# One bias row, moved from TensorE products to VectorE additions, in the expert stage of a fused graph layer and expert network

## The chip, the cores and the metric

The kernel runs on one core of one Trainium2 chip. The metric is the device time of one execution in microseconds (us): 2392.05 us is the median of three runs of the kernel before (2391.73 to 2393.15). All times of single instructions come from one profiled execution.

## The reference, cut to what matters

12,500 nodes with 256 features each, 200,000 weighted edges, eight experts with 512 hidden columns. In order:

```
x1  = x + segment_sum(support[src] * weight, dst) + b      # support = layernorm(x) @ W
xn  = layernorm(x1)
logits = mean(xn) @ Wr + br                               # one routing for all rows
(e0, e1), (w0, w1) = two experts and their weights        # softmax, load limit, top 2, softmax
y_e = gelu(xn @ W1[e] + b1[e]) @ W2[e] + b2[e]
out = x1 + layernorm(w0*y_e0 + w1*y_e1 + xn) * gamma + beta
```

The routing is known only once every row of `xn` is known. The change concerns the row `B2 = w0*b2[e0] + w1*b2[e1]`, the same for all nodes, which is added to each row ahead of the last layer norm.

## The kernel before, in words

**Tiles, groups and stages.** The nodes lie in 98 tiles of 128 rows, and these in 25 groups: group 0 has two tiles, the others four. While the edges are summed up (the first 1980 us or so), TensorE also computes all eight experts for groups 0 to 7 and keeps them in memory, since their routing isn't known yet. The other 17 groups, 8 to 24, which the code calls `post[0]` to `post[16]`, are computed in the last part, when the two experts are chosen. The change touches only this last part, from about 1985 us on.

**One stage of the last part.** TensorE runs over `k` (group) and, inside, over `i`, the eight blocks of 128 hidden columns (two experts with four each). At every step it computes `up(k+1, i)` (the hidden block of the next group: six products of 512 columns, lines 1548, 1551 and 1558) and then `down(k, i)` (twelve products of 256 columns, line 1579), each fp32 product being made of three products of split numbers (high by high, high by low, low by high). `down` collects its sums in PSUM banks 0 to 3: two banks, so four tiles of 256 columns, for each group, two groups in turn. At the end of `down(k, 7)` two more products of 512 columns (line 1584) add the row `B2`: a matrix of ones by `B2r`, in which the row stands split in two numbers, so that the sum over partitions gives `B2` on each row. Group 24 has its own order at the end: first two tiles, then one, then one, with its bias products at lines 1612 and 1617.

**What the other engines do in a stage.** ScalarE evaluates gelu for each hidden block twice, once as fp32 (`Ht`, line 908, four buffers) and once rounded (`Hhi`, line 911); `normal2` (line 842) makes the normalized rows `XN` of a group (three buffers) at step 6 of the stage before they are used (of groups 0 to 7 at step 4). VectorE subtracts the two (`low_h`, line 1229, giving `Hlo`) at each step. In between it has the work on finished groups: `total` adds the sums in PSUM to `XN`, giving `Z` (line 1246), and takes mean and variance (lines 1254 to 1260); `give` applies them with gamma and the residual row (lines 1267 and 1272). For groups 0 to 7, `total` weighs the two kept expert results instead (lines 1249 and 1251). GpSimd adds beta to the residual rows (line 607), takes the root of the variances (line 612), and adds `B2` to `XN` for groups 0 to 7 (line 605). The queue of SyncE stores results and loads the residual rows of the fourth group ahead (`XL`, four buffers).

**What sets the order.** Each engine's instructions stand in program order, written out by hand; semaphores with fixed counts hold the engines together. `up(k, i)` may write its PSUM bank when `Hhi` of four blocks before is done; ScalarE may write a buffer of `Ht` when VectorE has subtracted the block four before; `down(k, 0)` may start when `total` of group `k-2` has read the sums; `normal2` waits for its `XL` and for the `total` of three groups before. VectorE does, at stage `k`: `total` of group `k-2` at steps 0 and 1, the split of the next rows at step 2 (line 1139), `give` at steps 3 and 4, and in the stages with one of groups 0 to 7 also its `total` at steps 2 and 5 and its `give` at step 7. These stages are 2, 3, 5, 7, 9, 11, 13 and 15. After stage 16 come the four parts of `finish` (lines 1288 to 1311), for groups 23 and 24, with nothing else left to do on VectorE.

Of the kernel before, what the change touches and what calls it, by code (L numbers as in the profile page):

```python
# [113 lines left out]
def gnn_ffn(nc, x, dflat, srct, dstt, wt, W, b, Wr, br, W1, b1t, W2, b2, gamma, beta, cst, iota_e, evt, out):  # L114
# [13 lines left out]
    with ctx:  # L128
# [122 lines left out]
        B2h, B2l, B2t, B2r = late("B2h", [P, D], f32r), late("B2l", [P, D], f32r), late("B2t", [P, D]), late("B2r", [P, 2, D], f32r)  # L251
# [34 lines left out]
        assert len(pre_of) == AHEAD and max(pre_of) <= len(post) - 4  # L286
# [10 lines left out]
        s_xn, s_xb, s_xp = sem("act_xn"), sem("pool_xn"), sem("pool_x1")  # L297
# [326 lines left out]
        def _(e):  # L624
# [289 lines left out]
            for k in range(len(post) + 1):  # L914
                for i in range(HID):
                    if k < len(post):
                        hidden(k, i)
                    if k == 0 and i in (2, 3):
                        high_w2(i - 2)
                    if i == 1 and 1 <= k and k + 1 < len(post):  # L920
                        high(k + 1)
                    if i == 1 and k == 1 or i == 4 and k - 1 in pre_of:
                        normal2(n)
                        n += 1
                    if i == 6 and 1 <= k < len(post):
                        normal2(n)
                        n += 1
# [7 lines left out]
        def _(e):  # L935
# [267 lines left out]
            def bias_rows():  # L1203
                e.wait_ge(b2_in, 32)
                e.tensor_scalar(B2[:, :], b2s[:, 0, :], r1[:, 13:14], None, ALU.mult).then_inc(s_b2, 1)
                e.wait_ge(s_b2, 1)
                e.scalar_tensor_tensor(out=B2[:, :], in0=b2s[:, 1, :], scalar=r1[:, 14:15], in1=B2[:, :], op0=ALU.mult, op1=ALU.add).then_inc(s_b2, 1)
                e.wait_ge(s_b2, 2)
                e.tensor_copy(B2h[:, :], B2[:, :]).then_inc(s_b2, 1)
                e.wait_ge(s_b2, 3)  # L1210
                e.tensor_tensor(out=B2l[:, :], in0=B2[:, :], in1=B2h[:, :].bitcast(f32), op=ALU.subtract).then_inc(s_b2, 1)
                e.wait_ge(s_b2, 4)
                e.tensor_scalar(B2t[:, :], B2l[:, :].bitcast(f32), ident[:, 1:2], None, ALU.mult).then_inc(s_b2, 1)
                e.wait_ge(s_b2, 5)
                for c in range(2):
                    e.scalar_tensor_tensor(out=B2r[:, c, :], in0=B2h[:, :].bitcast(f32), scalar=ident[:, 0:1], in1=B2t[:, :], op0=ALU.mult, op1=ALU.add).then_inc(s_b2, 1)
# [13 lines left out]

            def total(n, k, some):
                g = order[n]
                m = len(tiles(g))
                for q in range(m)[some]:
                    if q == 0:
                        if g >= AHEAD:
                            e.wait_ge(s_xn, n + 1)
                        else:
                            e.wait_ge(s_xb, g + 1)
                        if n >= 3:  # L1240
                            e.wait_ge(out_st[n % 3], 16 * (n // 3))
                        if n >= 3 and order[n - 3] == 0:
                            e.wait_ge(out_last, 16)
                    if g >= AHEAD:
                        e.wait_ge(s_pdn, HID * (k + 1))
                        e.tensor_tensor(out=Z[:, n % 3, q, :], in0=ps[:, 2 * (k % 2) + q // 2, q % 2 * D:(q % 2 + 1) * D], in1=XN[:, n % 3, q, :], op=ALU.add).then_inc(s_z, 1)
                    else:
                        e.wait_ge(yp_in[g % 2], 32 * (g // 2 + 1))
                        e.scalar_tensor_tensor(out=Z[:, n % 3, q, :], in0=YP[g % 2][:, 0, q, :], scalar=r1[:, 13:14], in1=XN[:, n % 3, q, :], op0=ALU.mult, op1=ALU.add).then_inc(s_zy, 1)
                        e.wait_ge(s_zy, tiles(g)[0] + q + 1)  # L1250
                        e.scalar_tensor_tensor(out=Z[:, n % 3, q, :], in0=YP[g % 2][:, 1, q, :], scalar=r1[:, 14:15], in1=Z[:, n % 3, q, :], op0=ALU.mult, op1=ALU.add).then_inc(s_z, 1)
                for q in range(m)[some]:
                    e.wait_ge(s_z, first_of[n] + q + 1)
# [25 lines left out]
            def finish(j):  # L1279
                n, some = PARTS[j]  # L1280
                k, qs = len(post) - 2 + (n == NG - 1), range(some.start, some.stop)
                for q in qs:
                    if q == 0:
                        e.wait_ge(s_xn, n + 1)
# [28 lines left out]
            for k in range(len(post)):  # L1313
                n = place[post[k - 2]] if k >= 2 else None
                two = k - 2 in pre_of
                for i in range(HID):
# [5 lines left out]
                    if k == 0 and i == 7:  # L1322
                        bias_rows()
                    if k >= 2 and i == 0:
# [11 lines left out]
                    if two and i == 7:  # L1336
                        give(n + 1, slice(0, 4))
            for j in range(len(PARTS)):
                finish(j)

        @block.tensor
        def _(e):
# [222 lines left out]
            def down(k, i):  # L1565
# [9 lines left out]
                for q in range(m):  # L1575
                    rows = slice((m - 1 - q) * P, (m - q) * P)
                    acc = ps[:, 2 * (k % 2) + q // 2, q % 2 * D:(q % 2 + 1) * D]
                    for a, (hp, wp) in enumerate(((Hhi, W2h), (Hhi, W2l), (Hlo, W2h))):
                        ins = e.matmul(acc, hp[:, h, rows], wp[:, x_, f, :], start=(i == 0 and q % 2 == 0 and a == 0), stop=False, skip_group_check=True)  # L1579
# [14 lines left out]
            def products(acc, k, i, q, start):  # L1594
                x_, f, h = i // 4, i % 4, k % 2 * HID + i
                rows = slice((GT - 1 - q) * P, (GT - q) * P)
                for a, (hp, wp) in enumerate(((Hhi, W2h), (Hhi, W2l), (Hlo, W2h))):
                    ins = e.matmul(acc, hp[:, h, rows], wp[:, x_, f, :], start=(start and a == 0), stop=False, skip_group_check=True)
# [8 lines left out]
            for i in range(HID):  # L1607
# [3 lines left out]
                if i == HID - 1:  # L1611
                    ins = e.matmul(ps[:, 2 * (k % 2), :], ones_r[:, :], B2r[:, :, :].rearrange("p c d -> p (c d)"), start=False, stop=True, skip_group_check=True)
                ins.then_inc(s_pdn, 1)
            for q, acc in ((2, ps[:, 2 * (k % 2) + 1, 0:D]), (3, ps[:, 4, 0:D])):
                for i in range(HID):
                    products(acc, k, i, q, i == 0)
                e.matmul(acc, ones_r[:, :], B2r[:, 0, :], start=False, stop=True, skip_group_check=True).then_inc(s_pdn, 1)
# [39 lines left out]
```

## Time and profile before

| what | value |
|---|---|
| median of three runs | 2392.05 us |
| the profiled execution's own time | 2392.49 us |
| its span, first to last instruction | 2390.7 us |
| granted TensorE clock, mean | 0.985 of full speed |
| TensorE busy | 2216.3 us, 93% of the span |
| VectorE busy | 1024.2 us, 43% |
| ScalarE busy | 1193.5 us, 50% |
| GpSimd busy | 1597.0 us, 67% |

The span is the time between the first and the last instruction; the execution's own time has 1.8 us more around it. The busy shares are means over two very different parts: the sum over the edges, in which GpSimd issues the gathers and VectorE has little to do, and the last part, in which VectorE is busy most of the time and GpSimd little. A share of the whole span therefore says nothing of the stage that the change touches; that stage has to be cut out.

### The profile page before, as it was taken

How to read it: one execution, taken by the hardware profiler on the slowest of the kernel's cores; microseconds unless marked ns; L12 is line 12 of the kernel's file. 1: busy time of each engine (PE TensorE's matmuls, PEld its weight loads, DVE VectorE, ACT ScalarE, POOL GpSimd, SP SyncE). 2: the span in 40 equal slices, each digit the busy share in tenths (PEclk: the TensorE clock that was granted, in tenths of full speed). 3: DMA queues.
4: the chain of work that ended last, by engine and by line, in shares of the span. 5: the costliest groups of instructions: out<-in, count | busy, mean ns of one | idle time of the engine just before them, and what ended most of it. 6: DMA issues, size and time to landing. Idle time of an engine off the chain costs nothing.

```text
span 2390.7 us, 41711 instructions
## 1 busy us (share of the span) xinstructions
PE 2216.3 (93%) x9984; PEld 1740.0 (73%) x9985; DVE 1024.2 (43%) x2972; ACT 1193.5 (50%) x3203; POOL 1597.0 (67%) x1626
## 2 busy tenths in 40 slices
PE   2488899999999999999999999999999999999998
PEld 1366777776776777777777777767776777999998
DVE  7893223232232222233223323222222245898888
ACT  3577667665565555545534433322314116665664
POOL 6777777777777777777777777777777771332231
PEclk9999999999999999999999999999999999999999
DMA  9855667665665555656556555655565554333321
GB/s 372 329 168 158 204 201 246 182 191 182 186 183 179 182 178 169 192 178 185 186 176 192 186 184 178 196 157 180 181 198 158 184 162 128 118 115 107 133 89 54
DMA packets 226740, 425.79 MB, mean 178 GB/s; under 512 B 36675, under 2 KB 134774, under 8 KB 226600
## 3 DMA queue, kind: packets, MB, share of 16 engines
q0 software_dynamic: 75008, 204.90, 28.5%
q1 hardware_dynamic: 151160, 217.12, 27.7%
q10 hardware_dynamic: 432, 2.40, 0.3%
q14 instruction: 113, 0.93, 0.1%
q8 instruction: 27, 0.44, 0.1%
HBM read 341.53 MB, written 82.75 MB: 177 GB/s over the span
## 4 chain that ended last, share of the span: by engine, by line
PE 85%; ACT 6%; issue 3%; DVE 3%; DMA 2%; POOL 1%; ACTq 0%; DVEq 0%; SPq 0%; POOLq 0%
PE ps L1444 25%; PE ps L1427 18%; PE ps L1416 17%; PE ps L1579 8%; PE ps L1395 3%; PE ps L1548 3%; PE ps L1558 3%; PE ps L1551 3%; PE ps L1406 2%; PE ps L1407 1%; PE ps L1391 1%; DVE OH L1087 1%; ACT zv L710 1%; PE ps L1400 1%; ACT L704 1%
## 5 line engine op out<-in xcount | busy, mean ns | idle before, releaser
L588 POOL DMA_INDIRECT G<-xr_d,SRC x1467 | 1392.3, 949 | 446.9 <-issue 291.9
L1087 DVE TENSOR_SCALAR OH<-CST,DL,WR 128x128 f32<-128x128 f32 x1563 | 564.5, 369 | 1277.6 <-PE ps L1444 1076.2
L1444 PE MATMUL ps<-G,OH 128*128 x3126 | 737.4, 389 | 82.2 <-DVE OH L1087 61.6
L1444 PEld LDWEIGHTS ps<-G,OH 128*128 128x128 f32 x3126 | 596.9, 194 | 224.8 <-issue 146.6
L1427 PE MATMUL ps<-W2u,H 128*128 128x256 f32 x1920 | 432.2, 384 | 6.2 <-issue 5.9
L1416 PE MATMUL ps<-YU,W1u 128*128 128x512 f32 (+1 forms) x1024 | 425.5, 568 | 9.5 <-ACT H L783 8.4
L1427 PEld LDWEIGHTS ps<-W2u,H 128*128 128x128 f32 x1920 | 365.4, 192 | 67.7 <-issue 19.2
L1416 PEld LDWEIGHTS ps<-YU,W1u 128*128 128x128 f32 x1024 | 195.0, 191 | 205.6 <-issue 184.4
L791 ACT ACTIVATE YE<-ps 128x512 f32<-128x512 f32 (+1 forms) x128 | 72.6, 569 | 444.9 <-PE ps L1427 444.6
L783 ACT ACTIVATE H<-ps,b1a 128x512 f32<-128x512 f32 (+1 forms) x256 | 168.5, 660 | 225.2 <-PE ps L1416 224.9
L668 ACT ACTIVATE OHX<-OHT,WR 128x128 f32<-128x128 f32 x194 | 67.4, 394 | 212.3 <-PE ps L1444 209.4
L612 POOL TENSOR_TENSOR ZR<-ZV,mhalf 128x4 f32<-128x4 f32 (+1 forms) x23 | 29.5, 1283 | 199.2 <-DVE ZV L1260 199.2
L908 ACT ACTIVATE Ht<-ps,b1s 128x512 f32<-128x512 f32 x136 | 93.5, 688 | 135.6 <-PE ps L1558 130.7
L1229 DVE TENSOR_TENSOR Hlo<-Ht,Hhi 128x512 fp32r<-128x512 f32 x136 | 125.3, 929 | 51.4 <-ACT Hhi L911 50.8
L1579 PE MATMUL ps<-W2h,Hlo 128*128 128x256 f32 x512 | 145.1, 283 | 0.0
L1579 PE MATMUL ps<-W2l,Hhi 128*128 128x256 f32 x512 | 145.0, 283 | 0.0
L1579 PE MATMUL ps<-W2h,Hhi 128*128 128x256 f32 x512 | 144.4, 282 | 0.0
L588 POOL DMA_INDIRECT G<-in_x,SRC x96 | 93.0, 968 | 43.5 <-issue 25.6
L1395 PE MATMUL ps<-Wsb,AT 128*128 128x256 f32 x416 | 108.1, 383 | 0.7 <-ACT ps L690 0.7
L1579 PEld LDWEIGHTS ps<-W2h,Hhi 128*128 128x128 f32 x512 | 97.9, 191 | 5.4
L1579 PEld LDWEIGHTS ps<-W2l,Hhi 128*128 128x128 f32 x512 | 97.9, 191 | 5.0
L1579 PEld LDWEIGHTS ps<-W2h,Hlo 128*128 128x128 f32 x512 | 97.9, 191 | 0.0
(230 smaller groups left out, 2374.5 us busy)
## 6 DMA issues: line engine op xcount, KB each, us to landing
W1u<-in_W SPq DMA_DIRECT2D x64, 512.0 KB
W2u<-in_W SPq DMA_DIRECT2D x64, 512.0 KB
y_d<-YE SPq DMA_DIRECT2D x56, 512.0 KB, 5.4
G<-xr_d,SRC POOLq DMA_INDIRECT x1467
x_d<-X SPq DMA_DIRECT2D x98, 128.0 KB
yt_d<-YT SPq DMA_DIRECT2D x98, 128.0 KB, 3.2
XR<-in_x SPq DMA_DIRECT2D x97, 128.0 KB, 3.1
XL<-x_d SPq DMA_DIRECT2D x24, 512.0 KB, 4.7
```

What stands on the lines that cost most here:

```text
L588: e.indirect_dma_start(out=G[0:rows(s), held(s), :], out_offset=None, in_=x if s < FRESH else xr_d, in_offset=bass.IndirectOffsetOnAxis(ap ...
L783: e.activation(H[:, i, 0:w], ps[:, UP[i % 2], 0:w], ACT.Gelu, bias=b1a[:, u % E, i:i + 1]).then_inc(s_gelu, 1)
L791: e.activation(YE[:, u % 2, p * w:(p + 1) * w], ps[:, DN[p], 0:w], ACT.Copy).then_inc(s_ye, 1)
L908: e.activation(Ht[:, i % HB, 0:w], ps[:, 4 + i % HB, 0:w], ACT.Gelu, bias=b1s[:, i // 4, i % 4:i % 4 + 1]).then_inc(s_ht, 1)
L1087: e.tensor_scalar(OH[:, s % OHR, :], iota, DL[:, s:s + 1], WR[:, s + 1:s + 2], ALU.is_equal, ALU.mult).then_inc(s_oh, 1)
L1229: e.tensor_tensor(out=Hlo[:, h, 0:w], in0=Ht[:, i % HB, 0:w], in1=Hhi[:, h, 0:w].bitcast(f32), op=ALU.subtract).then_inc(s_hlo, 1)
L1395: e.matmul(ps[:, XB, 0:D], AT[:, c * P:(c + 1) * P], Wsb[:, c, :], start=False, stop=True, skip_group_check=True)
L1416: ins = e.matmul(ps[:, UP[i % 2], 0:m * P], W1u[:, c, i * P:(i + 1) * P], YU[:, c, 0:m * P], start=(c == 0), stop=(c == 1))
L1427: ins = e.matmul(ps[:, DN[p], h * D:(h + 1) * D], H[:, i, j * P:(j + 1) * P], W2u[:, i, :], start=(h == 0 and i == 0), stop=(i == 3), skip ...
L1444: e.matmul(ps[:, 0, 0:D], OH[:, r, :], Gf[:, bass.ds(g + r * D, D)], start=False, stop=True, skip_group_check=True).then_inc(s_main, 1)
L1548: e.matmul(ps[:, 4 + i % HB, 0:w], W1h[:, x_, c, f], YTh[:, k % 2, c, 0:w], start=(c == 0), stop=False)
L1579: ins = e.matmul(acc, hp[:, h, rows], wp[:, x_, f, :], start=(i == 0 and q % 2 == 0 and a == 0), stop=False, skip_group_check=True)
```

## The change: what it does

The products at lines 1584, 1612 and 1617 go, and with them the four tiles that held the split row and the five lines that filled them. Instead VectorE adds `B2` to `XN` in place, one instruction over the four tiles of a group, ahead of `total`. Two such additions stand in each even stage from 4 on (at step 0, and at step 5), where no group of 0 to 7 is handled; the first two stand in stage 1, the last at step 6 of stage 16. `total` sums and weighs two tiles with one instruction; `finish` still takes one tile at a time. ScalarE makes the last group's `XN` at step 3 of stage 16 rather than at step 6.

```diff
@@ ScalarE
-                    if i == 6 and 1 <= k < len(post):
+                    if i == (3 if k == len(post) - 1 else 6) and 1 <= k < len(post):
                         normal2(n)
@@ VectorE
-                e.wait_ge(s_b2, 2)
-                e.tensor_copy(B2h[:, :], B2[:, :]).then_inc(s_b2, 1)
...
-                for c in range(2):
-                    e.scalar_tensor_tensor(out=B2r[:, c, :], in0=B2h[:, :].bitcast(f32), scalar=ident[:, 0:1], in1=B2t[:, :], op0=ALU.mult, op1=ALU.add).then_inc(s_b2, 1)
+            def bias(k):
+                n, m = place[post[k]], len(tiles(post[k]))
+                e.wait_ge(s_xn, n + 1)
+                e.wait_ge(s_b2, 2)
+                e.tensor_tensor(out=XN[:, n % 3, 0:m, :], in0=XN[:, n % 3, 0:m, :], in1=B2[:, :].unsqueeze(1).to_broadcast([P, m, D]), op=ALU.add).then_inc(s_xc, 1)
@@ total
-                for q in range(m)[some]:
+                for q in range(m)[some][::2]:
...
+                    z, xn = Z[:, n % 3, q:q + 2, :], XN[:, n % 3, q:q + 2, :]
...
-                        e.tensor_tensor(out=Z[:, n % 3, q, :], in0=ps[:, 2 * (k % 2) + q // 2, q % 2 * D:(q % 2 + 1) * D], in1=XN[:, n % 3, q, :], op=ALU.add).then_inc(s_z, 1)
+                        e.tensor_tensor(out=z, in0=acc, in1=xn, op=ALU.add).then_inc(s_z, 2)
...
+                        e.scalar_tensor_tensor(out=z, in0=YP[g % 2][:, 0, q:q + 2, :], scalar=r1[:, 13:14], in1=xn, op0=ALU.mult, op1=ALU.add).then_inc(s_zy, 1)
@@ VectorE's order in stage k
+                    if k == 1 and i in (5, 7):
+                        bias(i // 6)
+                    if i == 0 and k >= 4 and k % 2 == 0:
+                        bias(k - 2)
                     if k >= 2 and i == 0:
                         total(n, k - 2, slice(0, 2))
...
+                    if i == 5 and k >= 4 and k % 2 == 0:
+                        bias(k - 1)
+                    if i == 6 and k == len(post) - 1:
+                        bias(k)
@@ TensorE, down
-                if i == HID - 1:
-                    e.wait_ge(s_b2, 7)
-                    for q in range(0, m, 2):
-                        w = min(2, m - q) * D
-                        ins = e.matmul(ps[:, 2 * (k % 2) + q // 2, 0:w], ones_r[:, :], B2r[:, :, :].rearrange("p c d -> p (c d)")[:, 0:w], start=False, stop=True, skip_group_check=True)
@@ TensorE, the last group
-                e.matmul(acc, ones_r[:, :], B2r[:, 0, :], start=False, stop=True, skip_group_check=True).then_inc(s_pdn, 1)
```

## Rows read from the trace of the kernel before

**Rows 1.** The page's second part: busy tenths in 40 slices.

```profile
PE   2488899999999999999999999999999999999998
...
DVE  7893223232232222233223323222222245898888
```

**Rows 2.** Waits of TensorE, 1985 to 2391 us: total, times, longest.

```profile
PE ps L1548 <- issue: 1.6, 1, 1.6
PE ps L1558 <- DVE W1l L1187: 0.4, 1, 0.4
```

**Rows 3.** Pairs of stages: us, then busy PE, PEld, DVE, ACT, POOL; clock, DMA.

```profile
2235.70:2281.72 46.02, 46.02 (x294) 41.78 (x293) 40.13 (x88) 27.87 (x48) 14.02 (x7) 1.00 0.35 115
...
2327.75:2372.55 44.80, 44.80 (x289) 40.80 (x289) 35.98 (x85) 25.21 (x42) 8.56 (x5) 1.00 0.15 48
```

**Rows 4.** Chain that ended last, 2355 to 2391 us: start, us, what.

```profile
2370.59 0.47 PE ps L1584 x2
...
2372.55 1.40 DVE Z L1288 x4
...
2388.07 0.48 DVE Z L1311
```

**Rows 5.** Same chain, 1900 to 2391 us: one step with bias products, one without.

```profile
2139.03 1.43 PE ps L1579 x12
2140.46 0.47 PE ps L1584 x2
2142.30 1.43 PE ps L1579 x12
2145.12 1.43 PE ps L1579 x12
```

**Rows 6.** All bias products of line 1584.

```profile
L1584 PE MATMUL ps<-B2r,ones_r x32: 396/397/398, 2025.2 to 2370.7; 128*128 128x512 f32 x32
```

**Rows 7.** VectorE's groups by line and shape, 1950 to 2391 us.

```profile
L1251 DVE SCALAR_TENSOR_TENSOR Z<-YP,r,Z 128x256 f32<-128x256 f32 x30 | 14.6, 485 | 1.1
...
L1220 DVE SCALAR_TENSOR_TENSOR W2l<-W2s,r,W2h 128x1024 fp32r<-128x1024 f32 x2 | 2.6, 1282 | 0.8 <-ACT W2h L894 0.8
```

**Rows 8.** VectorE in order of time, an even stage: start, us, instruction.

```profile
2261.91 0.74 DVE L1246 TENSOR_TENSOR Z<-ps,XN 128x256 f32<-128x256 f32 x2
...
2266.38 1.29 DVE L1139 TENSOR_TENSOR YTl<-YL,YTh 128x512 fp32r<-128x512 f32 x2
...
2273.09 1.98 DVE L1229 TENSOR_TENSOR Hlo<-Ht,Hhi 128x512 fp32r<-128x512 f32 x1 [0.83 <-ACT Hhi L911]
```

**Rows 9.** GpSimd in order of time, the same even stage.

```profile
2271.99 2.53 POOL L605 TENSOR_TENSOR XN<-XN,B 128x1024 f32<-128x1024 f32 x1 [4.66 <-ACT XN L842]
2274.48 2.85 POOL L607 TENSOR_TENSOR XL<-XL,be_bc 128x1024 f32<-128x1024 f32 x1
```

**Rows 10.** Waits of ScalarE, 2028 to 2370 us.

```profile
ACT XN L842 <- DMA XL<-x_d: 7.3, 1, 7.3
ACT Ht L908 <- DVE Hlo L1229: 4.9, 2, 4.0
```

**Rows 11.** ScalarE in order of time, around its longest wait.

```profile
2052.76 2.09 ACT L842 ACTIVATE XN<-XL,NR,R 128x256 f32<-128x256 f32 x4 [7.31 <-DMA XL<-x_d]
...
2055.33 0.67 ACT L911 ACTIVATE Hhi<-ps,b1s 128x512 fp32r<-128x512 f32 x1
```

**Rows 12.** Chain of TensorE, 2044 to 2060 us: the step that needs it.

```profile
2057.32 0.47 PE ps L1548 x2
```

**Rows 13.** VectorE in order of time, its last two subtractions.

```profile
2367.68 0.69 DVE L1229 TENSOR_TENSOR Hlo<-Ht,Hhi 128x512 fp32r<-128x512 f32 x1 [2.12 <-ACT Hhi L911]
2370.79 1.84 DVE L1229 TENSOR_TENSOR Hlo<-Ht,Hhi 128x512 fp32r<-128x512 f32 x1 [2.42 <-ACT Hhi L911]
```

**Rows 14.** ScalarE in order of time, the last group's `XN`.

```profile
2367.53 2.07 ACT L842 ACTIVATE XN<-XL,NR,R 128x256 f32<-128x256 f32 x4
```

**Rows 15.** GpSimd in order of time, its last operation.

```profile
2369.68 2.39 POOL L607 TENSOR_TENSOR XL<-XL,be_bc 128x1024 f32<-128x1024 f32 x1 [10.29 <-ACT XN L842]
```

More of the change, by code:

```diff
@@ L250, in gnn_ffn @@
         W2s = late("W2s", [P, 2, 4, D])
-        B2h, B2l, B2t, B2r = late("B2h", [P, D], f32r), late("B2l", [P, D], f32r), late("B2t", [P, D]), late("B2r", [P, 2, D], f32r)
         Ht = late("Ht", [P, HB, GT * P])
@@ L285, in gnn_ffn @@
         pre_of = {max(0, 2 * a - 1): a for a in range(AHEAD)}
-        assert len(pre_of) == AHEAD and max(pre_of) <= len(post) - 4
+        assert all(len(tiles(g)) % 2 == 0 for g in range(NG))
+        assert len(pre_of) == AHEAD and max(pre_of) <= len(post) - 4 and len(post) % 2 == 1
         order = [n for k, g in enumerate(post) for n in ((g, pre_of[k]) if k in pre_of else (g,))]
@@ L1233, in total @@
                 m = len(tiles(g))
-                for q in range(m)[some]:
+                for q in range(m)[some][::2]:
                     if q == 0:
                         if g >= AHEAD:
-                            e.wait_ge(s_xn, n + 1)
+                            e.wait_ge(s_xc, k + 1)
                         else:
@@ L1243, in total @@
                             e.wait_ge(out_last, 16)
+                    z, xn = Z[:, n % 3, q:q + 2, :], XN[:, n % 3, q:q + 2, :]
                     if g >= AHEAD:
                         e.wait_ge(s_pdn, HID * (k + 1))
-                        e.tensor_tensor(out=Z[:, n % 3, q, :], in0=ps[:, 2 * (k % 2) + q // 2, q % 2 * D:(q % 2 + 1) * D], in1=XN[:, n % 3, q, :], op=ALU.add).then_inc(s_z, 1)
+                        acc = ps[:, 2 * (k % 2) + q // 2, :].rearrange("p (t d) -> p t d", d=D)
+                        e.tensor_tensor(out=z, in0=acc, in1=xn, op=ALU.add).then_inc(s_z, 2)
                     else:
                         e.wait_ge(yp_in[g % 2], 32 * (g // 2 + 1))
-                        e.scalar_tensor_tensor(out=Z[:, n % 3, q, :], in0=YP[g % 2][:, 0, q, :], scalar=r1[:, 13:14], in1=XN[:, n % 3, q, :], op0=ALU.mult, op1=ALU.add).then_inc(s_zy, 1)
-                        e.wait_ge(s_zy, tiles(g)[0] + q + 1)
-                        e.scalar_tensor_tensor(out=Z[:, n % 3, q, :], in0=YP[g % 2][:, 1, q, :], scalar=r1[:, 14:15], in1=Z[:, n % 3, q, :], op0=ALU.mult, op1=ALU.add).then_inc(s_z, 1)
+                        e.scalar_tensor_tensor(out=z, in0=YP[g % 2][:, 0, q:q + 2, :], scalar=r1[:, 13:14], in1=xn, op0=ALU.mult, op1=ALU.add).then_inc(s_zy, 1)
+                        e.wait_ge(s_zy, (tiles(g)[0] + q) // 2 + 1)
+                        e.scalar_tensor_tensor(out=z, in0=YP[g % 2][:, 1, q:q + 2, :], scalar=r1[:, 14:15], in1=z, op0=ALU.mult, op1=ALU.add).then_inc(s_z, 2)
                 for q in range(m)[some]:
-                    e.wait_ge(s_z, first_of[n] + q + 1)
+                    e.wait_ge(s_z, first_of[n] + q // 2 * 2 + 2)
                     e.bn_stats(ZST[:, n % 3, q, :], Z[:, n % 3, q, :]).then_inc(s_zs, 1)
@@ L1283, in finish @@
                     if q == 0:
-                        e.wait_ge(s_xn, n + 1)
+                        e.wait_ge(s_xc, k + 1)
                         e.wait_ge(out_st[n % 3], 16 * (n // 3))
@@ L1578, in down @@
                     for a, (hp, wp) in enumerate(((Hhi, W2h), (Hhi, W2l), (Hlo, W2h))):
-                        ins = e.matmul(acc, hp[:, h, rows], wp[:, x_, f, :], start=(i == 0 and q % 2 == 0 and a == 0), stop=False, skip_group_check=True)
-                if i == HID - 1:
-                    e.wait_ge(s_b2, 7)
-                    for q in range(0, m, 2):
-                        w = min(2, m - q) * D
-                        ins = e.matmul(ps[:, 2 * (k % 2) + q // 2, 0:w], ones_r[:, :], B2r[:, :, :].rearrange("p c d -> p (c d)")[:, 0:w], start=False, stop=True, skip_group_check=True)
+                        ins = e.matmul(acc, hp[:, h, rows], wp[:, x_, f, :], start=(i == 0 and q % 2 == 0 and a == 0), stop=(i == HID - 1 and a == 2), skip_group_check=True)
                 ins.then_inc(s_pdn, 1)
@@ L1597, in products @@
                 for a, (hp, wp) in enumerate(((Hhi, W2h), (Hhi, W2l), (Hlo, W2h))):
-                    ins = e.matmul(acc, hp[:, h, rows], wp[:, x_, f, :], start=(start and a == 0), stop=False, skip_group_check=True)
+                    ins = e.matmul(acc, hp[:, h, rows], wp[:, x_, f, :], start=(start and a == 0), stop=(i == HID - 1 and a == 2), skip_group_check=True)
                 return ins
@@ L1610, in _ @@
                     ins = products(ps[:, 2 * (k % 2), q * D:(q + 1) * D], k, i, q, i == 0 and q == 0)
-                if i == HID - 1:
-                    ins = e.matmul(ps[:, 2 * (k % 2), :], ones_r[:, :], B2r[:, :, :].rearrange("p c d -> p (c d)"), start=False, stop=True, skip_group_check=True)
                 ins.then_inc(s_pdn, 1)
@@ L1615, in _ @@
                 for i in range(HID):
-                    products(acc, k, i, q, i == 0)
-                e.matmul(acc, ones_r[:, :], B2r[:, 0, :], start=False, stop=True, skip_group_check=True).then_inc(s_pdn, 1)
+                    ins = products(acc, k, i, q, i == 0)
+                ins.then_inc(s_pdn, 1)
 def kernel(**inputs):
```

7 lines of the change are left out of this document (1 added, 6 removed).

## The prediction

> **What bounds the kernel now.** First the slices of the page [rows 1]: TensorE is at nine tenths or more in nearly all of them, in the last part too; VectorE is at two or three tenths until slice 34 and at eight there. So the last part, from 1985 us, must be read by itself. Second, TensorE's waits there [rows 2]: in 406 us it waits 1.6 us once for instructions and 0.4 us once for VectorE, both at the beginning, and from then on for no other engine. Third, two neighbouring stages cut out [rows 3]: in 46.02 us TensorE is busy all 46.02, VectorE 40.13, at full clock. Up to the last `down`, TensorE alone sets the time. Fourth, the chain that ended last [rows 4]: it leaves TensorE at the last bias products and runs from 2372.55 us on VectorE alone to 2388.55, the four `finish` parts without a gap to speak of. So two things count: when TensorE ends its sixteen `down` loops, and when VectorE is free for `finish`.
>
> **Part 1, the bias products.** There are 32 of line 1584, two at the end of each of 16 stages [rows 6]. They take 0.47 us in the chain, but what counts is the spacing of the steps around them: from 2139.03 to 2142.30 with them, 3.27 us; from there to 2145.12 without, 2.82 us [rows 5]. Two products thus cost 0.45 to 0.47 us, as much as they last: nothing covers them. I take 0.456, which is also what the pair of stages says: 46.02 less 16 steps of 2.82 is 0.90 for two. Fifteen stages lie ahead of the last one: 15 x 0.456 = 6.8 us, all on the path. The sixteenth belongs to the seam with `finish` (part 3). Lines 1612 and 1617 run beside a VectorE that is behind TensorE by then; they give nothing.
>
> **Part 2, VectorE's books.** The addition is one instruction over 128x1024 with both inputs in SBUF; the trace has none on VectorE. The nearest rows: two subtractions of 512 columns end to end take 1.29 us [rows 8], one weighing over 1024 takes 1.28 [rows 7]. A lone one would save one start of about 0.1, so 1.2 to 1.3; I take 1.25. Free of cost it can't be, and its upper end is the wait for GpSimd, below. Two per pair of stages: +2.5 us. Against this the merged sums: a pair of 256 columns from PSUM takes 0.74, one of 512 about 0.69 as the last subtractions [rows 8, 13], so 0.05 each, 0.2 per pair of stages; eight weighings of 0.485 [rows 7] become four of about 0.69, 1.1 less, or nothing if a double tile took twice as long. Net +1.2 us (up to +2.3): VectorE goes from 40.1 to 41.4 us (at most 42.5) in a pair that shrinks to 45.1. It stays below TensorE, and `total`, `give` and the subtractions stay in the same order.
>
> Mean room isn't enough, since VectorE's work comes in heaps. What waits behind each addition is the next subtraction, behind that ScalarE's four `Ht` buffers, then TensorE's four banks. The trace shows how deep this cushion is: ScalarE was held up by VectorE twice, 4.9 us in all [rows 10], and TensorE never [rows 2]. The new additions stand in the even stages, which have no weighings, and delay a subtraction by 1.25 us each.
>
> The thinnest place is another: in stage 2 ScalarE waits 7.3 us for a residual block [rows 10, 11], which can be loaded only when VectorE has given back that buffer. The `Hhi` behind it is done at 2056.00 (2055.33 + 0.67), and the step that needs it starts at 2057.32 [rows 11, 12]: 1.3 us to spare. TensorE arrives there two bias pairs (0.9 us) earlier. The chain ahead of the load starts from step 0 of stage 2, one pair (0.46) earlier. Left over: 1.3 - 0.9 + 0.46, about 0.9 us. I cost it at nothing; if `give` there loses one more turn against GpSimd (2.5 us [rows 9]), TensorE loses 1.6 us once.
>
> **Part 3, the seam.** Before, the last bias products end at 2371.06 (2370.59 + 0.47 [rows 4]), but `finish` starts at 2372.55, when the last subtraction is done: it took 1.84 us instead of 0.69 [rows 13], because GpSimd's last operation ran from 2369.68 for 2.39 us [rows 15], set off by the last `XN` [rows 14]. That `XN` moves three steps, 8.5 us, ahead, and GpSimd's operation with it, over subtractions and a `give` that have time. Then the last subtraction starts one step after the one before: 2367.68 + 2.82 = 2370.50, lasts 0.69, and `finish` can start some 0.1 before its end as now, at 2371.1, against products done at 2370.59. That is 1.4 us earlier. The last addition, 1.25 us at step 6, fits between the subtractions (2368.4 to 2370.5), with 0.9 us to spare; the operation moved ahead can push the work of steps 4 and 5 back by up to its 2.4 us and use up that room. So 0.4 to 1.4 us; I take 1.3, nearer the upper end, since VectorE waits 2.1 and 2.4 us in these steps now [rows 13]. The 16 us of `finish` stay: the same instructions, and TensorE's last products end well ahead of them.
>
> **Sum.** 6.8 + 1.3 = 8.1 us off the profiled execution's 2392.49, 2384.4; that execution is 0.4 us above the median, so 2384.0 for a median. About 0.2%, 4.8 us, is what a measurement of this kernel can tell from no change.
>
> **A rule that speaks against it.** The subtraction that takes 0.69 us alone took 1.98 while GpSimd was adding [rows 8, 9]. The Trainium skill, SBUF — State Buffer, section "Who interferes with whom", says why: a VectorE instruction with two inputs in SBUF and a GpSimd instruction that reads SBUF exclude each other, and the second blocks for the whole of the first. The old sum, with one input in PSUM, is outside this rule and the new addition is inside it. The trace agrees on the subtraction; it has no such addition. What the rule would do here is the third rival.
>
> **The rivals.** (1) *The stages shrink, but the seam gives nothing and stage 2 costs a wait.* For it: only 0.9 us of room there, and GpSimd's moved operation. Price: 6.8 + 0.4 - 1.6 = 5.6 us, 2386.5. (2) *No change.* TensorE's freed 0.456 is only a wait under another name, because ScalarE or VectorE already paces the steps. Against it: steps with and without the products differ by exactly their length, and VectorE has 5.9 us idle per pair (46.02 - 40.13). It would leave the seam alone: 2391. (3) *Slower: VectorE becomes the bound through GpSimd.* The addition at step 5 of an even stage comes just where GpSimd does three operations of 2.5 us in a row, the first two at 2271.99 and 2274.48, the second of them at 2.85 with the turn it lost [rows 9]. If both additions of a pair each waited one operation out, 1.25 + 2.85, VectorE would need 40.1 + 8.2 - 1.3 = 47.0 us per pair, 1.0 more than TensorE's 46.02 now; over the six and a half pairs from stage 4 that is +6.5 us, less 1.8 for the four stages before, and no seam: 2396.8. The point from which it decides: 5.0 us more per pair than now (45.1) begins to cost TensorE, 5.9 more makes it slower than before. Against it: at step 0 of the even stage GpSimd has nothing of the kind, so only one of the two can meet it, and one waiting costs at most 1.2 + 2.85 = 4.1, still under 5.0.
>
> **Chances.** Forecast 0.70, with a range of its own of 2383.2 to 2385.2 (seam 0.4 to 1.4, and half a us of scatter between runs). Rival 1: 0.15, 2385.5 to 2387.5. Rival 2: 0.07. Rival 3: 0.08. Faster by over 0.2% (below 2387.3): 0.70 + 0.14 = 0.84; within: 0.01 + 0.07 = 0.08; slower: 0.08. The range takes in the forecast and rival 1. Its lower end: 15 x 0.47 + 1.4 = 8.5 us saved, and 1.0 for scatter (the three runs span 1.4): 2382.5. Its upper end is rival 1's, 2387.5.
>
> **What would show it.** Right: steps at the end of a stage 2.82 us apart like all others, pairs of stages of 45.1 us with TensorE without waits, VectorE at 41 to 42 us in them; additions of 1.2 to 1.3 us at step 0 and longer ones at step 5; the last subtraction at 0.69 us and `finish` about 1.2 us earlier against TensorE's last `down`; `finish` as long as before. Wrong: waits of TensorE for ScalarE's `Hhi` or VectorE's `Hlo`, above all near the end of stage 2 and in stages 4 and 5, where ScalarE already waited for VectorE; additions of over 3.5 us at both places; or a `finish` that starts as late behind the last `down` as now.

## The result

The changed kernel takes 2387.71 us, the median of 20 runs (2385.32 to 2389.94), against 2392.93 us for the kernel before, measured beside it in 20 runs (2389.25 to 2395.35). The ratio is 0.9978, with a 95% interval of 0.9971 to 0.9984: 5.2 us faster, where 8.1 were forecast, and the median lies 0.2 us above the upper end of the range. The kernel before came out 0.9 us above the 2392.05 us that the forecast started from, so those 0.2 us alone say little; the error to be explained is that of the last part, below.

The profiled executions, 2392.49 us before and 2386.08 us after, are cut at one point to see where: TensorE's first `down` product. What lies behind it is called the last part from here on (the first start of line 1579, now 1586, to the end of the span). Times in this table come from the two traces:

| us | before | after | difference |
|---|---|---|---|
| first `down` product to the end of the last one of line 1579 (1586) | 366.53 | 359.73 | -6.80 |
| from there to the first sum of `finish` | 1.96 | 4.04 | +2.08 |
| first sum of `finish` to the end of the span | 18.15 | 18.12 | -0.03 |
| last part | 386.64 | 381.90 | -4.74 |

The remaining 1.7 us of these two executions lie ahead of the last part, which the change doesn't touch; the last edge product ended at 1977.2 to 1979.3 us in eight of the profiled executions shown here, whatever the kernel, and at 1981.3 and 1982.9 in two, so that is taken for scatter. The last part hardly scatters: the same kernel, but for one masked register ahead of this part, gave 381.92 in a second profile. It is what the experiments are judged by.

So the products that were taken away gave all that they were to give, and the seam between TensorE's last `down` and `finish` gave 2.08 us back instead of adding 1.3. That is the whole error: 8.1 - 1.3 - 2.08 = 4.7.

### The profile page after: what moved, and what is told of

Its sections match the earlier page's. It is cut to its first block and busy times, and to the rows that moved or that the text cites. A ratio compares the mean times of both kernels' runs of the same rounds, so it can differ in the third digit from the quotient of the medians.

```text
span 2384.3 us, 41652 instructions
## 1 busy us (share of the span) xinstructions
PE 2211.0 (93%) x9949; PEld 1730.4 (73%) x9950; DVE 1052.3 (44%) x2924; ACT 1193.0 (50%) x3203; POOL 1598.6 (67%) x1626
## 5 line engine op out<-in xcount | busy, mean ns | idle before, releaser
L1220 DVE TENSOR_TENSOR Hlo<-Ht,Hhi 128x512 fp32r<-128x512 f32 x136 | 108.2, 810 | 20.3 <-ACT Hhi L911 20.3
```

What stands on the lines that cost most here:

```text
L1220: e.tensor_tensor(out=Hlo[:, h, 0:w], in0=Ht[:, i % HB, 0:w], in1=Hhi[:, h, 0:w].bitcast(f32), op=ALU.subtract).then_inc(s_hlo, 1)
```

## The profile after

The page's second part, busy tenths in 40 slices, looks as in [rows 1]; nothing of the error is to be seen in it:

```profile
span 2384.3 us, 41652 instructions
...
PE   2488999899999999999999999999998999999998
...
DVE  7883223232232223232322323232222235899999
```

TensorE's waits from 1975 us on (total, times, longest), which answer to [rows 2]; those that lie ahead of the last part are left out. VectorE holds TensorE up in no stage:

```profile
PE ps L1555 <- issue: 1.3, 1, 1.3
PE ps L1565 <- DVE W1l L1187: 0.6, 1, 0.6
```

Two neighbouring stages cut out (columns as in [rows 3]), in the middle of the last part and at its end:

```profile
2227.99:2273.11 45.12, 45.12 (x290) 40.99 (x288) 44.51 (x82) 27.68 (x48) 14.95 (x8) 1.00 0.34 117
2317.00:2362.12 45.12, 45.12 (x291) 41.00 (x290) 44.51 (x89) 25.07 (x44) 11.73 (x7) 1.00 0.19 59
```

The pair has shrunk from 46.02 to 45.12 us as forecast, and TensorE is busy in all of it. But VectorE is busy for 44.51 of it, not for 41.4. In the last pair, where it had 35.98 before, it now has the same 44.51: it is working off a backlog.

The seam. First VectorE in order of time (start, us, instruction; the time in brackets would be idle time before it, and there is none), which answers to [rows 4, 13]:

```profile
2362.09 0.68 DVE L1220 TENSOR_TENSOR Hlo<-Ht,Hhi 128x512 fp32r<-128x512 f32 x1
2362.69 1.21 DVE L1226 TENSOR_TENSOR XN<-XN,B 128x1024 f32<-128x1024 f32 x1
2363.82 0.68 DVE L1220 TENSOR_TENSOR Hlo<-Ht,Hhi 128x512 fp32r<-128x512 f32 x1
2364.43 1.21 DVE L1226 TENSOR_TENSOR XN<-XN,B 128x1024 f32<-128x1024 f32 x1
2365.56 0.68 DVE L1220 TENSOR_TENSOR Hlo<-Ht,Hhi 128x512 fp32r<-128x512 f32 x1
2366.16 1.40 DVE L1287 TENSOR_TENSOR Z<-ps,XN 128x256 f32<-128x256 f32 x4
```

Then ScalarE's last hidden block:

```profile
2361.32 0.68 ACT L911 ACTIVATE Hhi<-ps,b1s 128x512 fp32r<-128x512 f32 x1
```

That block is done at 2362.00 (2361.32 + 0.68), and the last `down` product of line 1586 ends at 2362.12. The last subtraction could have started at 2362.0; it starts at 2365.56, 3.56 us late, with two other subtractions and two additions of `B2` ahead of it. Before, the last one was not late but slow: 0.03 us behind its block and 1.84 long [rows 13].

How late VectorE is can be followed through the whole last part by the distance from the end of a block of `Hhi` to the start of its subtraction. At step 7 of the odd stages 3, 5, 7, 9, 11, 13 and 15 it is 5.46, 5.07, 4.65, 4.24, 3.83, 3.79 and 3.39 us: a backlog that shrinks by some 0.41 per pair of stages, but for the step from stage 11 to 13 (0.04). Before, at step 0 of the even stages 4, 6 and 8 it was 8.26, 4.62 and 2.63, and 2.63 is the same in all later ones: worked off by stage 8. VectorE's waits from 2060 us on show the same, one short wait in 320 us (in stage 13, at 2283.37 us: the pair that the backlog didn't shrink in), where before there were 35, 30.1 us in all:

```profile
DVE Hlo L1220 <- ACT Hhi L911: 0.3, 1, 0.3
```

And ScalarE now waits for VectorE 14 times instead of twice [rows 10]:

```profile
ACT Ht L908 <- DVE Hlo L1220: 35.8, 14, 5.2
ACT XN L842 <- DMA XL<-x_d: 7.3, 1, 7.3
```

**Where the backlog comes from.** The second of these waits is that of [rows 10, 11], in stage 2, and VectorE stands still with ScalarE (VectorE in order of time):

```profile
2045.32 1.28 DVE L1220 TENSOR_TENSOR Hlo<-Ht,Hhi 128x512 fp32r<-128x512 f32 x2
2053.89 1.86 DVE L1220 TENSOR_TENSOR Hlo<-Ht,Hhi 128x512 fp32r<-128x512 f32 x1 [7.29 <-ACT Hhi L911]
```

Both kernels have it. TensorE doesn't feel it, as forecast; VectorE's work of those 7.3 us is done later.

**Why it isn't worked off.** VectorE's pace while it is late is read from the same instruction two stages apart. The stages are VectorE's own, as above. Before, the first sum of stages 5 and 7 (VectorE in order of time):

```profile
2102.41 0.74 DVE L1246 TENSOR_TENSOR Z<-ps,XN 128x256 f32<-128x256 f32 x2
...
2144.73 0.74 DVE L1246 TENSOR_TENSOR Z<-ps,XN 128x256 f32<-128x256 f32 x2
```

After, the first sum of stages 9 and 11:

```profile
2192.00 0.67 DVE L1245 TENSOR_TENSOR Z<-ps,XN 128x512 f32<-128x512 f32 x1
...
2236.71 0.67 DVE L1245 TENSOR_TENSOR Z<-ps,XN 128x512 f32<-128x512 f32 x1
```

That is 42.32 us against TensorE's 46.02 before, a gain of 3.7 on the backlog for each pair, and 44.71 against 45.12 after, a gain of 0.41. Six pairs at 0.41 would take 2.5 off the 5.46 us of stage 3 (2.07 came off, to 3.39), and the delay can't be gone by the end. A VectorE that is on time was taken for the sum of the prediction, and its 40.1 us are less than the 42.3 of one that is late. The reason is GpSimd. Its additions stand in its queue behind the root of the variances (line 612), for which VectorE's results are needed; if VectorE is late, ScalarE has long made the rest ready and they start right behind that root (GpSimd in order of time, after):

```profile
2265.33 1.40 POOL L612 TENSOR_TENSOR ZR<-ZV,mhalf 128x4 f32<-128x4 f32 x1 [8.67 <-DVE ZV L1259]
2266.71 2.61 POOL L605 TENSOR_TENSOR XN<-XN,B 128x1024 f32<-128x1024 f32 x1
2269.28 5.40 POOL L607 TENSOR_TENSOR XL<-XL,be_bc 128x1024 f32<-128x1024 f32 x2
```

VectorE beside it:

```profile
2266.98 2.89 DVE L1220 TENSOR_TENSOR Hlo<-Ht,Hhi 128x512 fp32r<-128x512 f32 x1
2269.80 5.17 DVE L1266 SCALAR_TENSOR_TENSOR Z<-Z,ZMV,g_bc 128x256 f32<-128x256 f32 x2
```

A subtraction of 0.68 us takes 2.89, and two weighings by gamma that take 0.87 elsewhere in the same stages take 5.17. The backlog always has an instruction ready, so each operation of GpSimd holds one up for nearly its whole length: 2.2 + 4.3 = 6.5 us lost. In the kernel before the same three operations [rows 9] also meet three instructions, the first of them the subtraction of 1.98 us in [rows 8]; but a VectorE that is on time comes to them in their middle, after a wait for its block, and the three, of 1.98, 2.26 and 1.96 us, lose 4.1 us over 0.69 each. It is the lateness that makes the difference, and not the change: in stage 6 of the kernel before, where VectorE is still late, the same three operations cost it 6.4 us, 4.3 and 2.1 over 0.88 each (VectorE in order of time, before):

```profile
2134.28 5.17 DVE L1267 SCALAR_TENSOR_TENSOR Z<-Z,ZMV,g_bc 128x256 f32<-128x256 f32 x2
2139.38 3.02 DVE L1272 SCALAR_TENSOR_TENSOR Z<-Z,ZR,XL 128x256 f32<-128x256 f32 x2
```

With GpSimd's one operation in the odd stage, a pair of the kernel before loses 8.6 us to GpSimd while VectorE is late (stages 5 and 6) and 5.9 when it is on time (stages 11 and 12), which is enough for the 2.2 us between 40.1 and 42.3. In the changed kernel it loses 8.7 in every pair read (stages 5 and 6, 11 and 12).

**What the merged instructions are worth.** Two tiles of one weighed group, from the first weighing to the statistics behind it. After:

```profile
2242.51 0.74 DVE L1248 SCALAR_TENSOR_TENSOR Z<-YP,r,XN 128x512 f32<-128x512 f32 x1
2243.36 0.75 DVE L1250 SCALAR_TENSOR_TENSOR Z<-YP,r,Z 128x512 f32<-128x512 f32 x1
2244.15 0.75 DVE L1253 BATCH_NORM_STATS2 ZST<-Z 128x6 f32<-128x256 f32 x2
```

Before:

```profile
2243.14 0.48 DVE L1249 SCALAR_TENSOR_TENSOR Z<-YP,r,XN 128x256 f32<-128x256 f32 x1
...
2244.98 0.75 DVE L1254 BATCH_NORM_STATS2 ZST<-Z 128x6 f32<-128x256 f32 x2
```

1.64 us instead of 1.84, so 0.4 saved per pair of stages and not 1.1: from start to start a double weighing takes 0.82 us (1.64 over two) and a single one 0.46 (1.84 over four). A double one lasts 0.74 and not 0.69, and 0.11 us pass between its end and the start of the next, which needs its result (2243.25 to 2243.36). For the sums the same view gives 0.71 (2236.71 to 2237.42) against 0.67 before (2236.30 to 2236.97): a loss of 0.04 each where 0.05 were to be won. The merged sum is itself shorter (0.67 against 0.75 for the two), but the statistics of its first tile must wait for the whole of it, and 0.04 us more, while those of a single sum started before the second one had ended.

The Trainium skill (VectorE: DVE Perf Modes, section "The TRN2 errata — SBUF-src ops pay a fixed extra latency per instruction") advises tiles of 512 elements or more, because each instruction pays a fixed latency. The trace agrees for the weighings, by a tenth (1.64 against 1.84), and not for the sums ahead of the statistics.

The additions themselves are as forecast, all 17 of them (ns: shortest, median, longest):

```profile
L1226 DVE TENSOR_TENSOR XN<-XN,B x17: 1206/1210/1218, 2019.2 to 2364.4; 128x1024 f32<-128x1024 f32 x17
```

## The experiments

Theory A: VectorE inherits a delay from stages 2 to 4 and, with its new work, needs 44.7 us per pair of stages against TensorE's 45.1, so that it is still 3.56 us late at the end, and `finish` with it. The rivals are named in each expectation, B and C anew each time. The kernels were run in two sets, each beside the kernel before (2392.81 us in the first set, 2397.47 in the second, on another chip).

| run | last part, us | ratio to before, 95% interval |
|---|---|---|
| changed kernel again | 381.92 | 0.9980 (0.9970 to 0.9989) |
| moved `XN` alone | 385.29 | 0.9995 (0.9986 to 1.0005) |
| no addition | 378.39 | 0.9966 (0.9953 to 0.9978) |
| without the stall of stage 2 | 378.55 | 0.9968 (0.9956 to 0.9981) |
| addition twice | 400.77 | one run |
| addition by GpSimd | 396.97 | one run |
| one tile at a time | 382.25 | 0.9984 (0.9974 to 0.9994) |
| two tiles alone | 386.66 | 1.0002 (0.9992 to 1.0011) |

**The changed kernel again.** All kernels of this section hold the register that a wait of ScalarE in the first part compares with in a masked form; this run shows what that costs.

```diff
-                e.wait_ge(s_main, odd + 1)
+                e.wait_ge(s_main, e.snap((e.snap(thr_r) & 2047) + 1))
```

> The changed kernel itself, with one register masked ahead of a wait of ScalarE in the sum over the edges, as all kernels of this study have it. Both theories: the last part, counted from TensorE's first product of `down` to the end of the span, is 381.9 us as in the profile of the changed kernel (386.6 before), the first sum of `finish` starts 4.0 us after the end of TensorE's last `down`, and VectorE waits for nothing from 2060 us on.

Measured: 2387.67 us, a last part of 381.92, the seam again 4.04. It costs nothing.

**The moved `XN` alone**, in the kernel before.

```diff
-                    if i == 6 and 1 <= k < len(post):
+                    if i == (3 if k == len(post) - 1 else 6) and 1 <= k < len(post):
```

> The kernel before, with one thing of the change alone: ScalarE makes the last group's `XN` at step 3 of stage 16. Theory A, and the prediction's third part: with a VectorE that isn't behind, the last subtraction takes 0.69 us and `finish` starts at the end of the bias products, 1.4 us earlier than before: last part 385.2 us against 386.6. Rival C: the moved operation of GpSimd blocks VectorE in steps 3 to 5 and the gain is under 0.5 us, or a loss of up to 1 us.

Measured: a last part of 385.29, 1.35 us less than before. VectorE in order of time:

```profile
2370.12 0.69 DVE L1229 TENSOR_TENSOR Hlo<-Ht,Hhi 128x512 fp32r<-128x512 f32 x1 [2.12 <-ACT Hhi L911]
2370.82 1.42 DVE L1288 TENSOR_TENSOR Z<-ps,XN 128x256 f32<-128x256 f32 x4
```

The last subtraction takes 0.69 us instead of 1.84, and `finish` starts 0.61 us behind the last `down` product of line 1579. So the third part of the prediction (1.3) has the right mechanism and size where VectorE is on time, and the moved `XN` doesn't spoil the seam: rival C is out in this kernel.

**No addition on VectorE.** The output lacks the bias row for groups 8 to 24.

```diff
...
-                    if k == 1 and i in (5, 7):
-                        bias(i // 6)
-                    if i == 0 and k >= 4 and k % 2 == 0:
-                        bias(k - 2)
...
-                    if i == 5 and k >= 4 and k % 2 == 0:
-                        bias(k - 1)
-                    if i == 6 and k == len(post) - 1:
-                        bias(k)
```

> The changed kernel without VectorE's additions of the bias row (groups 8 to 24 get no bias; everything else is kept). Theory A: VectorE's work per pair of stages falls from 44.7 to 42.3 us, so 2.9 us of delay are worked off in each pair; it has none left by stage 14, `finish` starts about 0.6 us after the last `down`, last part 378.5 us. Rival C (the loss at the end is the operation of GpSimd that moved to step 3 of stage 16, about 2.2 us on VectorE): `finish` still starts 2 to 4 us after the last `down`, last part 380 to 382 us.

Measured: 378.39, 3.51 us less than the changed kernel. VectorE at the seam:

```profile
2363.72 0.69 DVE L1220 TENSOR_TENSOR Hlo<-Ht,Hhi 128x512 fp32r<-128x512 f32 x1 [2.13 <-ACT Hhi L911]
2364.33 1.41 DVE L1287 TENSOR_TENSOR Z<-ps,XN 128x256 f32<-128x256 f32 x4
```

VectorE is on time again (its delays have been close to those of the kernel before since stage 10: within 0.6 us, and 0.98 at one step of stage 16) and waits 2.13 us for the last block. GpSimd's moved operation is still there, so rival C is out. This shows that the additions are what makes `finish` late, but not yet whether it is all of them or the last two.

**Without the stall of stage 2.** The additions all stay; only the `XN` that waits 7.3 us for its residual block is made two steps later.

```diff
-                    if i == (3 if k == len(post) - 1 else 6) and 1 <= k < len(post):
+                    if k != 2 and i == (3 if k == len(post) - 1 else 6) and 1 <= k < len(post) or k == 3 and i == 0:
                         normal2(n)
                         n += 1
```

> The changed kernel, but ScalarE makes the `XN` of the third late group at step 0 of stage 3, not at step 6 of stage 2, so that it doesn't stand 7.3 us before a residual block that isn't there yet. Theory A (VectorE inherits a delay from stages 2 to 4 and, with 44.7 us of work in 45.1 us, can't work it off): the delay of the subtractions in stage 4 falls from 14 to about 7 us, is gone before stage 12, the first sum of `finish` starts 0.6 to 1 us after the last `down`, and the last part takes 378.5 us, 3.4 less than the changed kernel. Rival B (the additions at steps 0 and 5 make a delay of their own, whatever went before): the delay comes back to 9 to 12 us in every even stage and the last part stays at 381 to 382 us.

Measured: 378.55, 3.35 us less than the changed kernel, 8.09 less than the kernel before. ScalarE's waits in the last part:

```profile
ACT XN L842 <- DMA XL<-x_d: 1.6, 1, 1.6
```

VectorE at the seam, both of its last additions in their old place:

```profile
2363.48 1.21 DVE L1226 TENSOR_TENSOR XN<-XN,B 128x1024 f32<-128x1024 f32 x1
2364.61 0.68 DVE L1220 TENSOR_TENSOR Hlo<-Ht,Hhi 128x512 fp32r<-128x512 f32 x1
2365.22 1.07 DVE L1287 TENSOR_TENSOR Z<-ps,XN 128x256 f32<-128x256 f32 x3
```

The last subtraction is 0.22 us late instead of 3.56. An edit at 2050 us has moved the start of `finish`, 315 us later, with the last stage untouched: the delay at the end is inherited. Not all of the delay is: the longest one of stage 4 falls from 14.0 us only to 8.6, and that of the later even stages to 8.2, 7.7 and, from stage 10 on, 7.6. A had about 7 in stage 4 and none from stage 12 on, B 9 to 12 in every even stage. So the additions do make a delay of their own, as B says, though a smaller one; but it is a hump, and gone by step 7 of the odd stages (0.03 us from stage 9 on), and the last part is the one that A has. VectorE is busy in a pair of this kernel almost as long as in the changed one (two stages cut out, columns as above):

```profile
2230.38:2275.50 45.12, 45.12 (x289) 41.03 (x288) 44.12 (x82) 27.87 (x48) 14.61 (x8) 1.00 0.36 117
```

Its instructions meet GpSimd's operations as those of a late VectorE do (two weighings by gamma take 5.17 us here too, at 2268.36): stages 11 and 12 lose 8.6 us to them, and 5.6 in the run without additions. But 44.12 is still under 45.12.

This kernel computes the same output and, at 2385.03 us in the median (2383.57 to 2385.61, 6 runs) against 2387.67 of the changed one beside it, is the best version here.

**The addition twice.** The dose: the bias row is added a second time to each group, so the output holds it twice for groups 8 to 24.

```diff
                 e.tensor_tensor(out=XN[:, n % 3, 0:m, :], in0=XN[:, n % 3, 0:m, :], in1=B2[:, :].unsqueeze(1).to_broadcast([P, m, D]), op=ALU.add).then_inc(s_xc, 1)
+                e.wait_ge(s_xc, 2 * k + 1)
+                e.tensor_tensor(out=XN[:, n % 3, 0:m, :], in0=XN[:, n % 3, 0:m, :], in1=B2[:, :].unsqueeze(1).to_broadcast([P, m, D]), op=ALU.add).then_inc(s_xc, 1)
...
```

> The changed kernel with the bias row added to each group twice (two additions one after the other in place of one; the output holds the bias twice for those groups): VectorE gets some 1.25 us more per stage, 2.5 us a pair, and nothing else changes. Theory A (VectorE, not TensorE, sets the end of the changed kernel, from stage 4 on without a gap): all the additions from there on count in full, 12 to 15 of them, so a last part of 397 to 401, with the stages lengthened to VectorE's pace. Rival B (the mean room of the prediction, 41.4 us of work in 45.1 a pair, takes 2.5 us more): 381.9 to 384, TensorE's stages unchanged at 22.56.

Measured: 400.77, 18.9 us more. VectorE in order of time, the addition at step 5 of stages 8 and 10:

```profile
2200.80 1.21 DVE L1226 TENSOR_TENSOR XN<-XN,B 128x1024 f32<-128x1024 f32 x1
...
2248.01 1.22 DVE L1226 TENSOR_TENSOR XN<-XN,B 128x1024 f32<-128x1024 f32 x1
```

The pace is 47.21 us a pair, 2.5 more than 44.71, and above TensorE's 45.12. TensorE now waits:

```profile
PE ps L1560 <- DVE YTl L1139: 7.5, 5, 1.8
```

15 additions of 1.25 are 18.75: VectorE's new work counts almost to the full, as A has it. There is no cushion; 41.4 + 2.5 us would have fitted into 45.1.

**The addition by GpSimd**, for all groups as before only for groups 0 to 7.

```diff
-                if g < AHEAD:
-                    e.wait_ge(s_b2, 2)
-                    e.tensor_tensor(out=XN[:, n % 3, 0:m, :], in0=XN[:, n % 3, 0:m, :], in1=B2[:, :].unsqueeze(1).to_broadcast([P, m, D]), op=ALU.add).then_inc(s_xb, 1)
+                e.wait_ge(s_b2, 2)
+                e.tensor_tensor(out=XN[:, n % 3, 0:m, :], in0=XN[:, n % 3, 0:m, :], in1=B2[:, :].unsqueeze(1).to_broadcast([P, m, D]), op=ALU.add).then_inc(s_xb, 1)
...
-                            e.wait_ge(s_xc, k + 1)
+                        e.wait_ge(s_xb, n + 1)
...
-                    if k == 1 and i in (5, 7):
-                        bias(i // 6)
...
```

> The changed kernel with the bias added by GpSimd, for all groups as it already does for the first eight, and no such addition on VectorE. Theory A (VectorE's own instructions are late, and GpSimd holds it up in their turn: two of the weighings by gamma took 5.17 us beside GpSimd's work and under 2.4 without): VectorE loses its 2.44 us of additions a pair, and what GpSimd's additions take instead holds it up by nearly their length, 4 us or so a pair, so VectorE needs 46 to 46.5 us a pair of stages against TensorE's 45.1 and the last part is 388 to 394. Rival B (GpSimd works beside VectorE and costs it nothing): VectorE falls to 42.3 us a pair, it is on time at the end, and the last part is that of the kernel without the addition, 378.4.

Measured: 396.97. Two stages cut out (columns as above):

```profile
2240.00:2286.57 46.57, 45.37 (x289) 41.06 (x288) 46.05 (x80) 27.57 (x49) 19.64 (x10) 1.00 0.34 115
```

VectorE has two instructions less in the pair and yet is busy for 46.05 us instead of 44.51; VectorE never waits for another engine in this stretch, so GpSimd's additions cost it more than its own did: its pace is that of the two stages, 46.57 us, against 44.71. Six of its instructions are held up in a pair instead of four, 13.0 us instead of 8.7. That is nearly what A has (46 to 46.5), and B is out. The size of the last part was missed by 3 us: the longer stages make +10.0 us up to the last `down` (369.75), which was counted, and the seam of 9.09 us adds another 5.05 over the 4.04 of the changed kernel, which was not.

**One tile at a time**, the changed kernel with the sums and weighings of before.

```diff
-                for q in range(m)[some][::2]:
+                for q in range(m)[some]:
...
-                        e.tensor_tensor(out=z, in0=acc, in1=xn, op=ALU.add).then_inc(s_z, 2)
+                        e.tensor_tensor(out=Z[:, n % 3, q, :], in0=ps[:, 2 * (k % 2) + q // 2, q % 2 * D:(q % 2 + 1) * D], in1=XN[:, n % 3, q, :], op=ALU.add).then_inc(s_z, 1)
...
```

> The changed kernel with the sums and weighings of the last stage done one tile at a time, as before; the bias stays on VectorE. 'Last part' is the time from TensorE's first product of the last stage's down projection to the end of the span (386.6 us before, 381.9 in the changed kernel). The occupation of VectorE, start to next start, came to 2.87 us a pair of stages for the four merged sums against 2.66 for eight single ones, and to 3.27 for the merged weighings against 3.67: merging saves about 0.2 net, not the 1.3 of the prediction. Theory A (VectorE is behind from stage 4 to the end, so that every microsecond of its work counts, at these sizes): 0.15 to 0.2 us more a pair, seven pairs, so a last part of 382.7 to 383.4. Rival B (merging saves VectorE what the prediction put down, 1.3 us a pair): seven times 1.3, so near 390. Rival C (VectorE has a cushion and merging is nothing to the path): 381.9.

Measured: 382.25, 0.35 us more than the changed kernel. VectorE in order of time, the same addition as above:

```profile
2190.69 1.21 DVE L1226 TENSOR_TENSOR XN<-XN,B 128x1024 f32<-128x1024 f32 x1
...
2235.49 1.21 DVE L1226 TENSOR_TENSOR XN<-XN,B 128x1024 f32<-128x1024 f32 x1
```

A pace of 44.80 us against 44.71: merging saves 0.09 us a pair, less than the 0.15 to 0.2 expected, and far from the 1.3 of the prediction, which B (near 390) would have needed. The last part lies below the 382.7 to 383.4 of A and nearer to the 381.9 of C. What it adds stands at the seam, 4.36 us against 4.04, and VectorE doesn't wait once from 2060 us on, so there is no cushion; but the size of A was missed, in part because the changed kernel loses 0.4 us in stage 13 (its one wait) that this one doesn't.

**Two tiles alone**, in the kernel before: the opposite edit, the bias left with TensorE.

> The kernel before with the sums and weighings on two tiles at a time and nothing else: the bias stays with TensorE and the last normalisation at its old place. Theory A: before, VectorE had worked off its delay by the end (0.03 us late at the last subtraction) and TensorE sets the end, so the last part stays at 386.6, give or take 0.1, and the time at that of the kernel before. Rival B (merging takes 1.3 us a pair off something that sets the pace): 377 to 386. Rival C (a merged sum ahead of the statistics holds up the seam or the subtractions): above 387.

Measured: 386.66 against 386.64, and a ratio of 1.0002, as A has it; B (at most 386) and C (above 387) are out. VectorE at the seam, as before the change:

```profile
2370.50 1.85 DVE L1229 TENSOR_TENSOR Hlo<-Ht,Hhi 128x512 fp32r<-128x512 f32 x1 [2.41 <-ACT Hhi L911]
2372.27 1.07 DVE L1290 TENSOR_TENSOR Z<-ps,XN 128x256 f32<-128x256 f32 x3
```

Where VectorE is on time, what it saves is waited out.

## Why the prediction was wrong, by its own steps

**What bounds the kernel: right.** It named two things that count, when TensorE ends its `down` loops and when VectorE is free for `finish`. The first was forecast to 0.04 us (6.84 against 6.80); the second decided.

**Part 1, right.** 15 x 0.456 = 6.84 was forecast, 6.80 measured, and TensorE waits for nobody behind the first microseconds.

**Part 2, the step that failed.** It put VectorE at 41.4 us per pair of stages (at most 42.5); while it is late it needs 44.71. Of the 3.3 us between, 2.2 are the base: 40.1 is the busy time of a VectorE that is on time, in stages 11 and 12 [rows 3], where the pace of a late one, 42.32, stands in the same trace between stages 5 and 7. 1.2 are the merged instructions: forecast to save 1.3 together, they save 0.4 on the weighings, lose 0.2 on the sums, and 0.09 by the run with one tile at a time. The additions were sized right, 1.25 against 1.21, which takes 0.1 off again. The figure isn't missed through the inherited delay alone: without the stall VectorE is busy for 44.12 us of a pair, since the additions by themselves make it late when GpSimd's operations come. What followed from the wrong figure was the judgement of the heaps: the cushion was rightly seen to keep TensorE from waiting, but the delay behind it was taken for something that passes. It passes at the rate of the room per pair, and this fell from 3.7 us to 0.41. The stall of stage 2 was looked at only for what it does to TensorE (nothing, rightly); that VectorE loses the same 7.3 us, and needs room to make them good, was not in the sum.

**Part 3, right mechanism on a wrong condition.** Made alone, it gives 1.35 us; 1.3 was forecast. It needs VectorE to be waiting at steps 6 and 7 of stage 16, as it was before (2.1 and 2.4 us [rows 13]). In the changed kernel it is 3.56 us late there, and the seam costs 2.08 instead of giving 1.3. With the stall of stage 2 out of the way the sum comes out: 6.8 + 1.3 = 8.1 forecast, 386.64 - 378.55 = 8.09 measured. That is in part luck: VectorE is busy there for 44.12 us of a pair and not for 41.4, and this costs next to nothing only because it stays under 45.12.

**The rivals.** Rival 1 was nearest in its time (2386.5), but not by its mechanism: TensorE lost nothing at stage 2. Rival 2 is out with the stages at 22.56 us. Rival 3 had the engine right and the place wrong: GpSimd doesn't hold up the additions, none of which took over 1.22 us, but the subtraction and the weighings by gamma behind them, and VectorE stays 0.41 us per pair below the point where TensorE would have to wait; the run with the addition twice is beyond it. What the Trainium skill says on this (SBUF — State Buffer, section "Who interferes with whom": a VectorE instruction with two inputs in SBUF and a GpSimd instruction that reads SBUF exclude each other) agrees with the 5.17 us of two weighings beside GpSimd against 0.87 without; whether an instruction that the rule covers pays depends on when it runs, and the additions run where GpSimd is idle.

**The chances.** Faster by over 0.2% had 0.84; the ratio says 0.22% faster, with 0.16 to 0.29% in its interval, so that bound is neither clearly passed nor missed.

## What to carry to other kernels

An engine below the bound on average can still set the end, if it has been late once: what counts is its pace while it is late (the same instruction one period apart, in a stretch without waits) against the period, times the periods that are left. Shortening the period of the bounding engine takes that room from all the others, even where it gives them nothing to do. So before work is moved onto a second engine, look for the last stall that it suffers, and see whether it is made good by the end; here making one group's `XN` two steps later was worth 3.35 us of the last part, where the whole change had brought 4.74.

## What the runs showed of the hardware that was not expected

- Two dependent weighings over 512 columns take 1.64 us where four over 256 take 1.84; one sum over 512 ahead of the statistics takes 0.71 where two over 256 take 0.67.
- A late VectorE makes itself later: the same three operations of GpSimd cost it 6.5 us when it had a backlog and 4.1 when it had none.
- An addition given to GpSimd costs VectorE more than the same addition done on VectorE: a pace of 46.57 us per pair of stages against 44.71.
